# A mixture-of-experts layer: the last half sequence, until now run through every expert, is dealt out like the rest, and second expert matrices are read in place

**Profiler page.** How to read it: one execution, slowest core, us unless ns; L and a number is a source line. 1 busy time by engine, 2 the same in 40 slices (tenths; PEclk the granted TensorE clock), 3 DMA queues, 4 the chain that set the end, 5 groups by cost and what they waited for, 6 DMA issues and landing times.

```text
span 459.0 us, 8910 instructions
## 1 busy us (share of the span) xinstructions
PE 389.0 (85%) x2864; PEld 304.8 (66%) x2864; DVE 311.9 (68%) x989; ACT 214.0 (47%) x456; POOL 136.6 (30%) x139
## 2 busy tenths in 40 slices
PE   3563869998999999999999996899999999503995
PEld 2342757584468865788359852589999999403995
DVE  1368897988998679787996789853767554002544
ACT  1137484814744634424641353236586567101342
POOL 6761050532203104042710164500103001773002
PEclk9997879998999999999999997999999999955899
DMA  5999300000000000000182000112121221111023
GB/s 156 339 375 428 161 1 1 1 1 0 2 0 1 1 2 1 1 1 2 41 298 75 1 17 31 46 54 60 54 64 48 59 75 49 51 51 30 24 64 94
DMA packets 24022, 31.72 MB, mean 69 GB/s; under 512 B 4377, under 2 KB 18720, under 8 KB 22696
## 3 DMA queue, kind: packets, MB, share of 16 engines
q1 hardware_dynamic: 21416, 25.63, 15.9%
q0 software_dynamic: 2560, 5.52, 4.1%
HBM read 18.16 MB, written 12.98 MB: 68 GB/s over the span
## 4 chain that ended last, share of the span: by engine, by line
PE 60%; DVE 14%; issue 8%; another core or an unknown queue 7%; ACT 4%; POOL 3%; DMA 2%; DVEq 0%; POOLq 0%
PE bank L1061 8%; PE bank L1053 7%; PE bank L927 5%; PE bank L940 3%; PE bank L979 3%; PE bank L956 3%; PE bank L1024 3%; PE bank L874 3%; PE bank L894 2%; PE bank L1016 2%; PE bank L964 2%; PE bank L921 2%; PE bank L972 2%; DMA arena<-in_tables,idx 2%
## 5 line engine op out<-in xcount | busy, mean ns | idle before, releaser
L1266 ACT ACTIVATE arena<-bank,arena 128x128 f32<-128x128 f32 x168 | 47.9, 370 | 61.6 <-PE bank L1053 32.8
L1061 PE MATMUL bank<-w2s,arena 128*128 128x128 f32 x336 | 46.7, 285 | 23.9 <-issue 16.3
L1061 PEld LDWEIGHTS bank<-w2s,arena 128*128 128x128 f32 x336 | 43.1, 201 | 24.4 <-issue 16.5
L1714 DVE COPY w2s<-big 128x512 f32 x42 | 17.8, 424 | 46.8 <-remote 32.9
L719 POOL DMA_INDIRECT dealt<-xy,arena x28 | 31.2, 1114 | 33.9 <-DVE arena L1653 26.4
L927 PE MATMUL bank<-xT_f,wq 128*128 128x512 f32 x64 | 32.1, 643 | 0.4 <-DVE vv L1512 0.3
L1712 DVE COPY w1s<-big 128x512 f32 x42 | 17.9, 426 | 11.2 <-issue 5.6
L710 POOL TENSOR_TENSOR arena<-arena 128x8 f32<-128x8 f32 x4 | 7.0, 1740 | 61.7 <-DVE arena L1558 61.7
L1544 DVE TENSOR_TENSOR arena<-bank,causal 128x512 f32<-128x512 f32 x32 | 20.4, 684 | 5.1 <-PE bank L940 4.4
L927 PEld LDWEIGHTS bank<-xT_f,wq 128*128 128x128 f32 x64 | 12.7, 206 | 16.7 <-issue 13.4
L1053 PE MATMUL bank<-arena,w1s 128*128 128x128 f32 x160 | 20.9, 275 | 0.0
(11 more groups left out here) (284 smaller groups left out, 1003.7 us busy)
## 6 DMA issues: line engine op xcount, KB each, us to landing
dealt<-lb SPq DMA_DIRECT2D x7, 1024.0 KB, 13.3
big<-in_tv SPq DMA_DIRECT2D x2, 2048.0 KB
big<-in_ew SPq DMA_DIRECT2D x16, 256.0 KB, 5.4
arena<-dealt SPq DMA_DIRECT2D x20, 64.0 KB, 1.7
experts_out<-arena SPq DMA_DIRECT2D x5, 256.0 KB, 2.6
wq<-in_wq SPq DMA_DIRECT2D x1, 1024.0 KB, 18.0
out<-h SPq DMA_DIRECT2D x4, 256.0 KB
u<-dealt SPq DMA_DIRECT2D x8, 64.0 KB, 1.8
```

The source lines that it names most:

```text
L1061: last = pe.matmul(p[:, 0:D], hid[n % 2][:, c * P:(c + 1) * P], w2s[n % WAYS][:, c * D:(c + 1) * D], start=(c == 0), stop=(c == FC - 1))
L1266: last = act.activation(hid[n % 2][:, c * P:(c + 1) * P], of("K.up", n)[:, c * P:(c + 1) * P], ACT.Gelu, bias=eb1[:].rearrange("p e c -> p ...
```

**Old kernel.**

| stretch, us | PE busy | DVE busy | ACT busy | POOL busy | PE clock granted |
|---|---|---|---|---|---|
| 345 to 360 | 15.00 | 10.63 | 9.09 | 3.94 | 1.00 |
| 360 to 380 | 20.00 | 11.81 | 12.86 | 0.00 | 1.00 |
| 380 to 390 | 10.00 | 4.44 | 7.19 | 1.58 | 1.00 |
| 390 to 400 | 5.96 | 0.00 | 2.40 | 7.57 | 1.00 |
| 400 to 410 | 0.00 | 0.85 | 0.00 | 7.56 | 0.54 |
| 410 to 420 | 3.75 | 0.00 | 1.14 | 6.27 | 0.50 |
| 420 to 430 | 6.40 | 4.77 | 3.63 | 0.00 | 0.59 |
| 430 to 440 | 10.00 | 6.26 | 5.42 | 0.00 | 1.00 |
| 440 to 450 | 10.00 | 5.93 | 5.08 | 2.59 | 1.00 |
| 450 to 459 | 4.35 | 2.75 | 1.63 | 1.18 | 0.99 |

**Reference program.**

```python
B, S, D, E, F = 4, 512, 128, 8, 512
xf = layernorm(h).reshape(B * S, D)
probs = softmax(xf @ gate_w)                       # 8 experts
w, at = top_k(probs, 2)
combine = sum(one_hot(at, E) * w[..., None], axis=1)
for e in range(E):
    y = gelu(xf @ w1[e] + b1[e]) @ w2[e] + b2[e]   # w1[e] 128 x 512, w2[e] 512 x 128
    out = out + combine[:, e:e + 1] * y
return h + out.reshape(B, S, D)
```

**Patch.** The last sequence is dealt whole, as a second group of 15 tiles; section J is gone. The gathers of the last sequence signal for each 128 tokens, each 128 are added as they come, and their stores leave in two halves. The copy to `w2s` is gone: TensorE loads the expert's number into a register and reads the second matrix from `big`. The order of turns is set anew. In the diff, cut to its core, "..." stands for what is left out.

```diff
@@ -28,14 +28,13 @@
 
 
 
-HALF = T // 2
 LEAD = 3
-CHUNKS = (LEAD * T, (B - LEAD - 1) * T + HALF)
+CHUNKS = (LEAD * T, (B - LEAD) * T)
 CAP = tuple(n * P for n in CHUNKS)
 NT = tuple((2 * n * P - E) // P + E for n in CHUNKS)
 BATCHES = [(g, j, min(T, NT[g] - j)) for g in range(2) for j in range(0, NT[g], T)]
 OF_TILE = [(g, j) for g in range(2) for j in range(NT[g])]
-PART = (T, T, T, HALF)
+PART = (T,) * B
 LAST = (LEAD - 1, B - 1)
 OWN = 20
 WAYS = 3
@@ -111,73 +110,69 @@
     "Q.pe": ["tr"],
     "Q.act": ["x"],
     "K.dve2": ["y"],
-    "K.dve": ["w1", "w2"],
+    "K.dve": ["w1"],
     "K.pe": ["up"],
     "K.pe2": ["down"],
     "K.act": ["ht"],
     "Y.dve": [x % t for t in range(T) for x in ("a%d", "b%d")],
-    "J.pe": ["up%d" % c for c in range(FC // 2)],
-    "J.pe2": ["down"],
-    "J.act": ["ht%d" % c for c in range(FC)],
-    "J.dve": ["y%d" % t for t in range(HALF)],
 }
 
 
@@ ORDER, the parts named in the text @@
 "sp"
...
+        "W3.0 W4.0 X10.0 W5.0 W6.0 W7.0 X11.0 W8.0 W9.0 W10.0 W11.0 U0.0 U1.0 U2.0 U3.0"),
-        "X10.0 W3.0 W4.0 W5.0 W6.0 W7.0 W8.0 W9.0 W10.0 U0.0 U1.0 U2.0 U3.0"),
 "pool" (end)
...
         "F3.3 I2.1 R1.3 R2.3 I3.1 R3.3 Y0.0 Y1.0 Y2.0 Y3.0"),
 "pe" (end)
...
-        "K24.3 K26.1 K25.3 K27.1 K26.3 K28.1 K27.3 K29.1 K28.3 K30.1 K29.3 Q8.0 Q9.0 K30.3 K31.1 Q10.0 J2.0 K32.1 "
-        "J3.0 J2.2 K31.3 K33.1 K32.3 K34.1 K33.3 K35.1 K34.3 K36.1 K35.3 K37.1 K36.3 K38.1 K37.3 K39.1 J3.2 K38.3 "
-        "K40.1 K39.3 K41.1 K40.3 J4.0 J5.0 K41.3 J4.2 J5.2 J6.0 J7.0 J6.2 J7.2"),
+        "K27.1 K26.3 K28.1 K27.3 K29.1 K28.3 K30.1 Q8.0 K29.3 K30.3 K31.1 K32.1 Q9.0 Q10.0 K31.3 K33.1 K32.3 "
+        "K34.1 K33.3 Q11.0 K35.1 K34.3 K36.1 K35.3 K37.1 K36.3 K38.1 K37.3 K39.1 K38.3 K40.1 K39.3 K41.1 K40.3 "
+        "K42.1 K41.3 K43.1 K42.3 K44.1 K43.3 K45.1 K44.3 K45.3"),
 "dve" (end)
...
-        "K41.0 K39.4 J3.3 K40.4 K41.4 Y1.1 J4.3 Y2.1 J5.3 J6.3 J7.3 Y3.1"),
+        "K45.0 K40.4 K41.4 K42.4 K43.4 K44.4 K45.4 Y0.1 Y1.1 Y2.1 Y3.1"),
@@ -384,7 +378,7 @@
         rw1 = big[:, 0:E * FF].rearrange("p (e f) -> p e f", e=E)
         rw2 = big[:, E * FF:].rearrange("p (e f) -> p e f", e=E)
         rest = [x[:].rearrange("p t c -> p (t c)")[:, k * T * D:(k + 1) * T * D].rearrange("p (t c) -> p t c", t=T)
-                for x in (u, fs, sq) for k in range(2)]
+                for x in (u, fs, sq, ht) for k in range(2)]
         homes = dict(zip([(g, j) for g, j, m in BATCHES if g or j >= OWN], rest))
 
         def tiles(g, j, m):
@@ -392,8 +386,6 @@
             if g or j >= OWN:
                 return homes[g, j // T * T][:, j % T:j % T + m, :]
             return xg0[:, j:j + m, :]
-        hj = [ht[:].rearrange("p c s -> p (c s)")[:, i * FC * HALF * P:(i + 1) * FC * HALF * P]
-              .rearrange("p (c s) -> p c s", c=FC) for i in range(2)]
         s1_i = few("s1_i", [P, 2, T])
         g1t = sb("g1t", [P, D])
         g2r = sb("g2r", [P, P])
@@ -516,7 +506,7 @@
         s_xg = [ctx.enter_context(nc.semaphore("s_xg%d" % q)) for q in range(len(BATCHES))]
         s_ys = [ctx.enter_context(nc.semaphore("s_ys%d" % g)) for g in range(2)]
         s_ew = [ctx.enter_context(nc.semaphore("s_ew%d" % e)) for e in range(E)]
-        s_yg = [ctx.enter_context(nc.semaphore("s_yg%d" % b)) for b in range(B)]
+        s_yg = [[ctx.enter_context(nc.semaphore("s_yg%d_%d" % (b, t))) for t in range(T if b == B - 1 else 1)] for b in range(B)]
         s_out = ctx.enter_context(nc.semaphore("s_out"))
         block = ctx.enter_context(nc.Block())
 
@@ -582,16 +572,14 @@
                 sp.dma_start(rw2[:, e, :], a["ew2"][:, e, :]).then_inc(s_ew[e], 16)
 
             def section_U(b, ph):
-                if b < B - 1:
-                    wait(sp, "Y.dve.b3", b)
-                else:
-                    wait(sp, "Y.dve.b1", b)
-                    wait(sp, "J.dve.y1", E - 1)
-                sp.dma_start(out[b * S:(b + 1) * S, :].rearrange("(t p) d -> p t d", p=P),
-                             h[:, b * T:(b + 1) * T, :]).then_inc(s_out, 16)
+                for t in range(0, T, T if b < B - 1 else 2):
+                    m = T if b < B - 1 else 2
+                    wait(sp, "Y.dve.b%d" % (t + m - 1), b)
+                    sp.dma_start(out[b * S + t * P:b * S + (t + m) * P, :].rearrange("(t p) d -> p t d", p=P),
+                                 h[:, b * T + t:b * T + t + m, :]).then_inc(s_out, 16)
 
             each("sp", {"X": section_X, "W": section_W, "V": section_V, "U": section_U})
-            sp.wait_ge(s_out, 16 * B)
+            sp.wait_ge(s_out, 16 * (B + 1))
 
         @block.gpsimd
         def _(pool):
@@ -734,7 +722,7 @@
                             at = b % LEAD * T + t
                             pool.indirect_dma_start(
                                 yg[b][:, k, t, :], None, ys[g],
-                                bass.IndirectOffsetOnAxis(ap=posi[g][:, k, at:at + 1], axis=0)).then_inc(s_yg[b], 16)
+                                bass.IndirectOffsetOnAxis(ap=posi[g][:, k, at:at + 1], axis=0)).then_inc(s_yg[b][t if b == B - 1 else 0], 16)
 
             each("pool", {"A": section_A, "B": section_B, "O": section_O, "D": section_D, "H": section_H,
                          "E": section_E, "F": section_F, "I": section_I, "R": section_R, "Y": section_Y})
@@ -1005,26 +993,6 @@
                         last = pe.matmul(p[:, t * P:(t + 1) * P], cT[:, t * P:(t + 1) * P], eb2[:], start=True, stop=True)
                     did(last, "I.pe.b2", b)
 
-            def section_J(e, ph):
-                if ph == 0:
-                    for n in range(FC // 2):
-                        p = room(pe, "J.up%d" % n, e)
-                        wait(pe, "I.act.xT", B - 1)
-                        pe.wait_ge(s_ew[e], 32)
-                        for k in range(2):
-                            c = 2 * n + k
-                            last = pe.matmul(p[:, k * HALF * P:(k + 1) * HALF * P], rw1[:, e, c * P:(c + 1) * P],
-                                             xT_i[:, HALF * P:], start=True, stop=True)
-                        did(last, "J.pe.up%d" % n, e)
-                if ph == 2:
-                    p = room(pe, "J.down", e)
-                    wait(pe, "J.act.ht3", e)
-                    for t in range(HALF):
-                        for c in range(FC):
-                            last = pe.matmul(p[:, t * P:(t + 1) * P], hj[e % 2][:, c, t * P:(t + 1) * P],
-                                             rw2[:, e, c * D:(c + 1) * D], start=(c == 0), stop=(c == FC - 1))
-                    did(last, "J.pe2.down", e)
-
             def section_R(b, ph):
                 if ph == 1:
 
@@ -1055,16 +1023,19 @@
                     did(last, "K.pe.up", n)
                 if ph == 3:
                     p = room(pe, "K.down", n)
-                    wait(pe, "K.dve.w2", n)
+                    wait(pe, "Z.dve.ei", g)
+                    for k in range(E if n == 0 else 0):
+                        pe.wait_ge(s_ew[k], 32)
+                    e = pe.value_load(eid[g][0:1, j:j + 1], min_val=0, max_val=E - 1)
                     wait(pe, "K.act.ht", n)
                     for c in range(FC):
                         last = pe.matmul(p[:, 0:D], hid[n % 2][:, c * P:(c + 1) * P],
-                                         w2s[n % WAYS][:, c * D:(c + 1) * D], start=(c == 0), stop=(c == FC - 1))
+                                         big[:, bass.ds(e * FF + (E * FF + c * D), D)], start=(c == 0), stop=(c == FC - 1))
                     did(last, "K.pe2.down", n)
 
             each("pe", {"T": section_T, "A": section_A, "C": section_C, "O": section_O, "D": section_D,
                          "H": section_H, "E": section_E, "F": section_F, "G": section_G, "I": section_I,
-                         "J": section_J, "R": section_R, "Q": section_Q, "K": section_K})
+                         "R": section_R, "Q": section_Q, "K": section_K})
 
         @block.scalar
         def _(act):
@@ -1267,18 +1238,9 @@
                                               bias=eb1[:].rearrange("p e c -> p (e c)")[:, bass.ds(e * FC + c, 1)])
                     did(last, "K.act.ht", n)
 
-            def section_J(e, ph):
-                if ph == 1:
-                    tables(GELU)
-                    for c in range(FC):
-                        wait(act, "J.pe.up%d" % (c // 2), e)
-                        wait(act, "J.pe2.down", e - 2)
-                        did(act.activation(hj[e % 2][:, c, :], of("J.up%d" % (c // 2), e)[:, c % 2 * HALF * P:(c % 2 + 1) * HALF * P],
-                                           ACT.Gelu, bias=eb1[:, e, c:c + 1]), "J.act.ht%d" % c, e)
-
             each("act", {"T": section_T, "B": section_B, "C": section_C, "O": section_O,
                          "D": section_D, "H": section_H, "E": section_E, "F": section_F, "G": section_G,
-                         "I": section_I, "J": section_J, "Q": section_Q, "K": section_K})
```

(29 more changed lines are left out.)

**Effect.** Slower: a run takes 0.82% more time than it did.

The changed kernel takes 465.8 us (median of 10 runs, 465.01 to 467.97) against 462.16 us for the kernel before, measured beside it: a ratio of 1.0082, 95% interval 1.0062 to 1.0102. It is 0.8% slower. Its profiled execution took 466.49 us, the span is 464.8 us. The two profiled executions lie 5.7 us apart and the medians 3.6, so differences read between the two traces come out about 2 us larger than what the change cost.

The account below looks back on a forecast made before the run. TensorE was taken as the bound except in one hole tied to GpSimd's gathers: gathers start at about 381, hole ends at about 415, tiles end at 439.5, an 18 us tail, span 457.6; forecast 459.5 us, range 448 to 469.

Parts of the forecast that it names:

- The hole would keep its length: From the first group's 24 gathers, engines stand still some 34 us; starting at about 381, this ends at about 415.
- my upside: In the wait during the first group's gathers: it shrinks without VectorE's stalled w2s copies, winning 10 us or more.
- The gathers would start 7 us earlier, at 381: Ahead of the first group's gathers: only experts 0 and 1 of the dense part vanish, 7 us of TensorE.
- After the hole 12 tiles, some 24 us: After the wait at the first group's gathers: 12 tiles remain for TensorE, from about 415 to 439.5.
- the three terms of 21.5, 0.8 and 1.6: After the wait at the gathers: 21.5 us for 12 tiles, 0.8 for transposes, 1.6 for slow clock following idleness.
- The tail would be 18 us: After the last tile: 3.1 us to the first gather, gathers 9.7, landing 1.7, additions 0.7, store 2.7; 15.3 before.
- my strongest way to a slower kernel: In TensorE's tiles: register load and addresses cost 0.2 us in each of 46 tiles, 9 us, giving 469 us.

**Why the prediction was wrong.**

The prediction was 459.5 us and faster; measured were 465.8 us and 0.8% slower. The main cause: the dense products had been filling time in which the tiles could not run, so that removing 28 us of them gave back only 10 (the kernel before without them took 452.3 us against 462.3), while what stands in their place cost 13.5 us. Set side by side, the traces of the kernel without the dense part and of the changed kernel say where: the first gathers start at 388.12 and 387.49, so nothing is lost or won up to there; from the release of TensorE's signals to the last tile's copy it is 13.8 and 23.4 us, for four more tiles; from that copy to the end it is 14.0 and 19.8 us, for four more gathers. The new order of turns and the second matrix in place are in these differences too; the latter alone made 0.9 us.

**The hole would keep its length: right.** I tied it to the 24 gathers of the first group and took it as 34 us whatever TensorE has to do. From the first gather to TensorE's released signals it was 34.0 to 34.1 us in all eight kernels, among them the one without the dense part (388.12 to 422.21), the one with the copies of first matrices moved ahead of the routing (390.49 to 424.59), and one that has them moved and leaves out half the scatters of the last sequence (380.84 to 414.86). That it would shrink without the second copies was my upside; it did not, in the kernel before with the second matrix in place either (390.59 to 424.54).

**The gathers would start 7 us earlier, at 381: this step failed, and it is most of the error.** I subtracted the products of two experts from TensorE's path as if they were pure load. They stood in the gap in which the last sequence is routed. Without them TensorE waited 3.1 us for a copy of a first matrix, then ran ten microseconds at a granted clock of 0.62, the low level (1.2 GHz) for most of it, and the gathers began at 387.49. That is 6.5 us late, more than the 2.5 us by which single executions differ here (390.03 in a kernel with the same program up to that point). The profile of before has no such wait, because the work that covered it was there; the test would have been to ask what stands next in TensorE's list when those products go, and what it waits for. Two causes hold the gap open side by side: VectorE's list had the copies behind the routing arithmetic, and eight scatters in place of four kept TensorE's signals back until they had ended. With the copies moved ahead alone the kernel took 468.6 us, with half the scatters alone 465.3, with both 456.7, and then the gathers did start at 380.84.

**After the hole 12 tiles, some 24 us: right in the total, but by luck, since its terms cancel.** From the signals' release at 421.6 to the last tile's copy at 445.02 it was 23.4 us. But TensorE had 20 products left and not 24 (17.9 us instead of 21.5), since it ran the others inside the hole, and no transposes (0 instead of 0.8). The low clock cost it 3.0 us instead of 1.6 (four products from 423.00 to 429.53), 1.4 us passed from the release to its first matmul, and 0.7 in a wait ahead of the last product. In a kernel with the same program up to there the whole stretch took 20.9 us. The sum was also off by itself: 415 and the three terms of 21.5, 0.8 and 1.6 make 438.9, and I wrote 439.5.

**The tail would be 18 us: mis-sized, it was 19.8.** The gathers came as summed, eight at 1.25 us from 3.1 us after the last tile. But after the last one I counted 1.7 us for landing, 0.7 for the additions and 2.7 for the store, 5.1 us in all, and it was 6.9, because the end is set by GpSimd: its closing drain ended 6.6 us after its last gather, 2.3 us after SyncE had seen the last store. In the kernel before the drain ended at 457.4 and SyncE was done with the last store at 458.8, so it cost nothing there. With half of the last gathers left out the kernel took 461.4 us, 4.4 us less.

**TensorE's register load and computed addresses, my strongest way to a slower kernel at 0.2 us per tile: not the cause.** Together with the removal of the second copies, and nothing else changed in the kernel before, they moved the time from 461.1 to 462.0 us, 0.02 us a tile and at most 0.04 by the interval. That the slack of about 0.5 us ahead of each second product hides them is consistent with this and was not tested by itself.

The error in the span is then 6.5 us in the start of the gathers and 1.8 in the tail, less 1 in between, of which 0.6 is the slip in the sum: 464.8 instead of 457.6, to rounding.

What I leave open is why TensorE's signals wait for GpSimd's string, what makes the stretch after the hole differ by 2.5 us between executions, and how short a string has to be to do no harm; the length of the first group's string was not varied. The kernel in which the gap closed leaves out half the scatters of the last sequence, so it shows the cause and is no version to use. Whether all eight scatters could be issued where they hurt less was not tried.

**What to carry to other kernels.**

Work that can run at any time is worth its duration only where the engine would otherwise run something else. Before subtracting it, look up for each piece what the engine would do in its place: here 18 of 28 us had covered a gap, a hole and a tail. When several causes can keep an engine idle at one place, removing one of them may show nothing; a single edit that wins nothing does not clear its cause. And in a program that ends with a string of GpSimd's indirect DMAs, count the string and the drain behind it, and not only the last store.

**What the runs showed of the hardware that I had not expected.**

- During strings of indirect DMAs issued by GpSimd, TensorE's semaphores count up late. Outside them the update follows the start of a product's last matmul by 0.29 us at full clock. In a string of 24 gathers it followed by up to 29.1 us (392.46 to 421.57), in a string of eight scatters by up to 8.3 us (357.25 to 365.53 in the kernel with the copies of first matrices moved ahead), and the last ones came 1.5 to 1.7 us after eight scatters (361.87 to 363.36, 363.88 to 365.53) and 4.3 us after 24 gathers (417.31 to 421.57). In a string of four scatters, in the kernel with the gap closed, the worst was 3.4 us (353.79 to 357.19), and what was outstanding came at 357.19 to 357.47, 0.9 to 1.2 us after the string. VectorE, ScalarE and TensorE then stand idle with their input ready, and TensorE's clock falls besides: 0.50 from 410 to 420 us.
- GpSimd's closing drain ended 5.9 to 6.6 us after its last gather in all eight kernels, among them 451.49 to 457.4 before, 457.93 to 464.5 after, 452.85 to 459.1 with half of the last gathers, 443.79 to 449.8 without the dense part and 448.88 to 455.2 with the gap closed.
- A register load and register addresses in every second product, with the second copies gone, cost 0.02 us each, at most 0.04 by the interval (462.0 against 461.1 us for 42 tiles). The Trainium skill, "TensorE: Matmul & The Clock Gate", section "Architectural detail: the array is 16× 32×32, not 1× 128×128", gives TensorE's queue as 64 deep. Whether instructions queued ahead are what hides the load no run here shows; the products still follow each other every 0.89 us.
